# Tail of a four-layer kernel: the mixed rows' turns, z's quantisation and its rounding in other places, and two pairs of banks for gate and up products

**Profiler page.** The page is one execution under the profiler, slowest core; times in us unless marked ns, Lnnn a source line. Parts: engine busy times, 40 slices in busy tenths (PEclk is TensorE's granted clock), DMA queues, the critical chain, the costliest instruction groups (busy, mean ns, idle before and its releaser), DMA issues.

```text
span 2270.8 us, 26133 instructions
## 1 busy us (share of the span) xinstructions
PE 1779.2 (78%) x7332; PEld 1161.0 (51%) x7332; DVE 1659.6 (73%) x2800; ACT 1127.5 (50%) x1756; POOL 629.2 (28%) x447
## 2 busy tenths in 40 slices
PE   2121999987999999996969898888886477778875
PEld 1111887764444444444757776776674233333331
DVE  7798796886889999996554467676665367777774
ACT  6788212102777777774421142434212577777760
POOL 0211322484444444444412010010000023322322
PEclk9555999998999999998989899999997699999997
DMA  5633221124898777847110112221422611111111
GB/s 167 240 121 106 71 84 33 29 29 121 250 283 230 205 190 191 226 104 249 66 42 0 45 58 91 72 83 59 128 72 63 143 29 47 46 46 46 45 39 33
DMA packets 245755, 237.47 MB, mean 105 GB/s; under 512 B 98143, under 2 KB 173550, under 8 KB 245504
## 3 DMA queue, kind: packets, MB, share of 16 engines
q1 hardware_dynamic: 225616, 202.28, 29.5%
q0 software_dynamic: 20016, 33.73, 7.7%
HBM read 250.82 MB, written 73.73 MB: 143 GB/s over the span
## 4 chain that ended last, share of the span: by engine, by line
PE 34%; DVE 27%; issue 11%; DMA 11%; ACT 10%; POOL 3%; SPq 3%; ACTq 0%; DVEq 0%; POOLq 0%
PE bank L2207 10%; PE bank L2098 5%; PE bank L2222 4%; POOL slots L1964 2%; DMA wt<-in_L_ffn_w_dram 2%; PE bank L2112 2%; PE bank L891 2%; PE bank L865 2%; PE bank L869 2%; PE bank L2203 1%; DVE nf L1180 1%; PE bank L2134 1%; DMA zg<-zrow,slot_token 1%; DVE XT L1300 1%; DVE wv L1319 1%
## 5 line engine op out<-in xcount | busy, mean ns | idle before, releaser
L2207 PE MATMUL bank<-ring_all,zTs 128*128 x640 | 291.2, 598 | 5.9 <-issue 5.6
L2002 POOL DMA_INDIRECT acc<-oe,slot_token x80 | 139.9, 1749 | 229.6 <-ACT oe L1782 223.1
L2207 PEld LDWEIGHTS bank<-ring_all,zTs 128*128 128x128 f32 x640 | 116.0, 191 | 125.9 <-issue 125.7
L2222 PE MATMUL bank<-ring_all,hTs 128*128 x320 | 151.4, 595 | 2.0 <-DVE hTs L1483 1.9
L2280 PE MATMUL bank<-W1h,Zh 128*128 128x512 f32 x256 | 104.3, 407 | 26.9 <-DVE cwb L1568 15.1
L2280 PE MATMUL bank<-W0h,Zh 128*128 128x512 f32 x256 | 105.6, 412 | 20.3 <-DVE cwb L1568 10.6
L2055 PE MATMUL bank<-ident,sg 128*128 128x128 f32 x64 | 17.7, 433 | 118.8 <-DVE sg L1259 118.7
L2280 PE MATMUL bank<-W0l,Zh 128*128 128x512 f32 x256 | 103.5, 404 | 0.0
L2280 PE MATMUL bank<-W0h,Zl 128*128 128x512 f32 x256 | 103.4, 404 | 0.0
L865 PE MATMUL bank<-gT,mzT 128*128 128x512 bf16 x256 | 72.1, 407 | 39.9 <-ACT sl L759 39.9
L2280 PE MATMUL bank<-W1l,Zh 128*128 128x512 f32 x256 | 102.5, 400 | 0.0
(11 more groups left out here) (402 smaller groups left out, 5180.3 us busy)
## 6 DMA issues: line engine op xcount, KB each, us to landing
ring_all<-in_L_ffn_we_dram SPq DMA_DIRECT2D x240, 512.0 KB
wt<-in_L_ffn_w_dram SPq DMA_DIRECT2D x64, 256.0 KB
ratios<-ro SPq DMA_DIRECT2D x48, 256.0 KB, 3.1
acc<-zero SPq DMA_DIRECT2D x2, 4096.0 KB, 18.6
back<-acc SPq DMA_DIRECT2D x32, 256.0 KB
r<-ratios SPq DMA_DIRECT2D x32, 256.0 KB, 3.3
raw<-in_L_ffn_ws_dram SPq DMA_DIRECT2D x24, 256.0 KB, 3.3
ek<-fek SPq DMA_DIRECT2D x18, 256.0 KB, 3.8
```

The source lines that it names most:

```text
L2002: g.indirect_dma_start(out=accs[t % 2], out_offset=bass.IndirectOffsetOnAxis(ap=slot_token[:, t:t + 1], axis=0), in_=oe[t % 3][:, :], in_o ...
L2207: mm = pe.matmul(hbk[1][t % 2][:, :], zTs[t % 2][:, c, :], weights(c), start=(c == 0), stop=(c == C - 1))
L2222: mm = pe.matmul(obk[1 + t % 2][:, :], hTs[t % 2][:, m, :], weights(C + m), start=(m == 0), stop=(m == 1))
```

**Old kernel.**

| what | value |
|---|---|
| median of three runs | 2269.73 us (2268.09 to 2272.58) |
| the profiled execution | 2272.49 us, its span 2270.8 us |
| PE, PEld busy | 1779.2 us (78%), 1161.0 us (51%) |
| DVE, ACT, POOL busy | 1659.6 us (73%), 1127.5 us (50%), 629.2 us (28%) |
| granted TensorE clock | 0.905 over the span |
| 1870 to 2140 us: PE, DVE, ACT, POOL busy | 212.80, 209.75, 199.57, 80.37 of 270.00 us |

**Computes.**

```python
# every layer: x = x + ffn(cond(x, side, side, w, u, c)); the tail is layers 2 and 3
def cond(r, k, v, w, u, c):          # k = v = side: the ratio does not depend on x
    ...
    base = jax.nn.sigmoid(r.astype(jnp.float32)) * (num / jnp.maximum(den, 1e-08))
    out = base * (0.8 + 0.2 * tf)
    return out.astype(r.dtype)

def _L2_ffn_ref(x, w1, b1, w2, b2):
    def _act_quant(x):
        scale = 127.0 / jnp.clip(jnp.max(jnp.abs(x), axis=-1, keepdims=True), EPS, None)
        return jnp.clip(jnp.round(x * scale), -128.0, 127.0) / scale
    ...
    h = jax.nn.gelu(_bitlinear(x, w1, b1), approximate=False)
    return _bitlinear(h, w2, b2)     # quantised rows times ternary weights, plus a bias

def _L3_ffn_ref(x, w_gate, w_up, w_down):
    ...
    gate = _mx_linear(x, w_gate)     # rows rounded to small floats in blocks of 32
    up = _mx_linear(x, w_up)
    inter = jax.nn.silu(gate) * up
    return _mx_linear(inter, w_down)
```

**Change tried.** Four things are moved. TensorE turns the mixed rows of tile t+2 within the w2 products of pass t, after nine of the sixteen, and no longer at the head of pass t+1. VectorE quantises z after the second copy of the w1 products, ahead of the first maximum over a Gelu. ScalarE rounds z after the first Silu. Gate and up products of odd k go into the two banks of `bh`, those of even k stay in `bg` and `bu`; so each waits for the reader two back, and on odd k also for the last copies of the w1 products, and the first two w1 products wait for the last readers of the gate and up banks.

```diff
--- before.py
+++ after.py
@@ -638,10 +638,10 @@
                         at_least(v, s_qh, 2 * i)
                     hk = hh[:, k * D:(k + 1) * D]
                     v.scalar_tensor_tensor(hk, bh[k % 2][:, :], sb2[:, 4:5], b1b[:, k * D:(k + 1) * D], ALU.mult, ALU.add).then_inc(s_hv, 1)
+                    if k == 1 and "A" in stages:
+                        quantise_z()
                     if k:
                         gelu_max(k - 1)
-                    if k == 2 and "A" in stages:
-                        quantise_z()
 
                 gelu_max(HC - 1)
                 v.wait_ge(s_hm, HC * i + HC)
@@ -655,7 +655,7 @@
                         at_least(v, s_i8, 2 * d)
                     v.wait_ge(s_sl3, HC * d + k + 1)
                     v.wait_ge(s_up, HC * d + k + 1)
-                    v.tensor_tensor(it[:, k * D:(k + 1) * D], sl[k % 2][:, :], bu[:, :], ALU.mult).then_inc(s_gv, 1)
+                    v.tensor_tensor(it[:, k * D:(k + 1) * D], sl[k % 2][:, :], (bu, bh[1])[k % 2][:, :], ALU.mult).then_inc(s_gv, 1)
                 if "C" in stages and k == 0:
                     v.wait_ge(s_sg3, c + 1)
                     v.wait_ge(s_t5, c + 1)
@@ -744,19 +744,19 @@
                     act.wait_ge(s_hv, HC * i + k + 1)
                     hk = hh[:, k * D:(k + 1) * D]
                     act.activation(hk, hk, ACT.Gelu).then_inc(s_ge, 1)
-            if "A" in stages:
-                act.wait_ge(s_ca, CA * a + 3)
-                act.activation(tq[:, :], bz_t[:, :], ACT.Identity, bias=magic[:, 0:1], scale=stA[1 - slot][:, 2:3]).then_inc(s_mg, 1)
-                act.wait_ge(s_mg, a + 2)
-                at_least(act, s_t3, a)
-                act.activation(qz[:, :], tq[:, :], ACT.Identity, bias=magic[:, 1:2]).then_inc(s_qz, 1)
             if "D" in stages:
                 act.activation(warm[:, 1:2], magic[:, 0:1], ACT.Silu)
             for k in range(HC):
                 if "D" in stages:
                     act.wait_ge(s_gp, HC * d + k + 1)
                     at_least(act, s_gv, HC * d + k - 1)
-                    act.activation(sl[k % 2][:, :], bg[:, :], ACT.Silu).then_inc(s_sl3, 1)
+                    act.activation(sl[k % 2][:, :], (bg, bh[0])[k % 2][:, :], ACT.Silu).then_inc(s_sl3, 1)
+                if "A" in stages and k == 0:
+                    act.wait_ge(s_ca, CA * a + 3)
+                    act.activation(tq[:, :], bz_t[:, :], ACT.Identity, bias=magic[:, 0:1], scale=stA[1 - slot][:, 2:3]).then_inc(s_mg, 1)
+                    act.wait_ge(s_mg, a + 2)
+                    at_least(act, s_t3, a)
+                    act.activation(qz[:, :], tq[:, :], ACT.Identity, bias=magic[:, 1:2]).then_inc(s_qz, 1)
                 if "B" in stages and k < 2:
                     part = slice(k * HH, (k + 1) * HH)
                     act.wait_ge(s_hs, i + 1)
@@ -825,19 +825,25 @@
 
         def body(t, slot, stages):
             a, i, c, d, e = t + 1, t, t - 1, t - 2, t - 3
-            if "A" in stages:
-                pe.wait_ge(s_z2, a + 1)
+            def turn_mixed(n):
+                pe.wait_ge(s_z2, n + 1)
                 turn(lambda k: z2T[:, k, :], C, bz_t, ident, s_t1)
-                pe.wait_ge(s_xc, a + 1)
-                at_least(pe, s_xk, a)
-                at_least(pe, s_z3, c)
+                pe.wait_ge(s_xc, n + 1)
+                at_least(pe, s_xk, n)
+                at_least(pe, s_z3, n - 2)
                 turn(lambda k: xcol[:, k, :], C, bx, ident, s_t2)
+
+            more = "A" in stages and not (isinstance(a, int) and a == NT - 1)
+            if isinstance(t, int) and t == -1:
+                turn_mixed(0)
             for k in range(HC):
                 if "B" in stages:
                     if k == 0:
                         pe.wait_ge(s_e3, i + 1)
                         pe.wait_ge(s_wT, 16)
                     at_least(pe, s_hv, HC * i + k - 1)
+                    if "E" in stages and k < 2:
+                        at_least(pe, (s_sl3, s_gv)[k], HC * e + 4)
                     for q in range(C):
                         mm = pe.matmul(bh[k % 2][:, :], qzT[:, q, :], w1T[:, q, k * D:(k + 1) * D], start=(q == 0), stop=(q == C - 1))
                     mm.then_inc(s_hp, 1)
@@ -860,13 +866,17 @@
                 pe.wait_ge(s_e6, d + 1)
                 pe.wait_ge(s_wT, 16 * 4)
                 for k in range(HC):
-                    at_least(pe, s_sl3, HC * d + k)
+                    at_least(pe, s_sl3, HC * d + k - 1)
+                    if "B" in stages and k % 2:
+                        at_least(pe, s_hv, HC * i + 3)
                     for q in range(C):
-                        mm = pe.matmul(bg[:, :], mzT[:, q, :], gT[:, q, k * D:(k + 1) * D], start=(q == 0), stop=(q == C - 1))
+                        mm = pe.matmul((bg, bh[0])[k % 2][:, :], mzT[:, q, :], gT[:, q, k * D:(k + 1) * D], start=(q == 0), stop=(q == C - 1))
                     mm.then_inc(s_gp, 1)
-                    at_least(pe, s_gv, HC * d + k)
+                    at_least(pe, s_gv, HC * d + k - 1)
+                    if "B" in stages and k % 2:
+                        at_least(pe, s_hv, HC * i + 4)
                     for q in range(C):
-                        mm = pe.matmul(bu[:, :], mzT[:, q, :], uT[:, q, k * D:(k + 1) * D], start=(q == 0), stop=(q == C - 1))
+                        mm = pe.matmul((bu, bh[1])[k % 2][:, :], mzT[:, q, :], uT[:, q, k * D:(k + 1) * D], start=(q == 0), stop=(q == C - 1))
                     mm.then_inc(s_up, 1)
             if "A" in stages:
                 pe.wait_ge(s_qz, a + 1)
@@ -888,8 +898,13 @@
                 for q in range(F // P):
                     if q % HT == 0:
                         pe.wait_ge(s_e4, 2 * i + q // HT + 1)
+                    if q == HT + 1 and more:
+                        turn_mixed(a + 1)
                     mm = pe.matmul(bo[:, :], qhT[:, q, :], w2T[:, q, :], start=(q == 0), stop=(q == F // P - 1))
                 mm.then_inc(s_op2, 1)
+            elif more:
+                pe.wait_ge(s_e3, a + 1)
+                turn_mixed(a + 1)
 
         passes(pe, body)
```

**Estimate beforehand.** A chain through ScalarE's list was taken to bound each pass; gains of 3.5 us, taken as 3.2, over thirteen passes give 42 us. Forecast 2228 us, between 2212 and 2245, faster with chance 0.95.

**After the run.** The kernel now needs 2.4% less time.

The changed kernel takes 2216.34 us (2211.13 to 2217.29) against 2270.93 us: 54.6 us less, a ratio of 0.9756 with a 95% interval of 0.9737 to 0.9775; each is the median of four runs, the profiled one among them. The profiled execution took 2211.13 us, its span is 2209.4 us (before 2270.8).

What follows compares the result with a forecast made beforehand.

Steps and rivals of the forecast that it cites:

- the predicted sum: Steady tail: all gains together 3.5 us a pass, taken as 3.2 because new waits would fill some gaps.
- The bound: Steady tail: no engine full; a 28.0 us pass bound by a chain where ScalarE stands oftenest, always in list order.
- Turns and quantisation: Mixed rows turned within w2 products: 0.4 us a pass; z quantised while VectorE waits for a Gelu: 1.3 us.
- Banks and rounding: Before Silu: two bank pairs end ScalarE's idle, about 1.3 us a pass; rounding z later saves no work.
- Silu idle: ScalarE idles 14.1 us in ten passes before Silu, for gate products waiting for the one bank.
- an addition that comes sooner with the Silus: VectorE's addition, which the second sigmoid needs, comes sooner when the Silus do: 0.5 us a pass.
- The number of passes: Tail: thirteen passes hold all stages, 42 us in all; the shorter passes add little.
- The prediction's way to a slower kernel: Later Silus queue behind z's rounding, pass length stays, turns lengthen w2: 13 x 0.9 us more, 2281 us; slower 0.02.

**Why the kernel became faster, and where the prediction was right and wrong.**

The main cause: with the same work, a full pass of the tail went from 27.65 to 24.01 us in the mean, because ScalarE and VectorE no longer stand in their lists behind work that could run beside them. The place of one piece counted most: with z rounded ahead of the first Silu again, and all else of the change kept, the kernel took 2245.4 us instead of 2216.3. With z quantised late again (between the third and fourth copy of the w1 products) it took 2241.2, with the mixed rows turned at the head of the pass 2231.3, with one pair of banks 2231.2. These four losses add to 84 us and the whole gain is 54.6, so the parts are no sum: what one piece is worth depends on the others, and in three of the four runs (all but the one pair of banks) slow w2 products came on top.

One pass of before beside one of after, in four stretches of the timeline, and the mean gain of twelve passes. Lines of the pass before (start us, us, engine, line, work, [idle before]):

```profile
2090.79 1.14 ACT L768 ACTIVATE qh<-hh,magic 128x1024 bf16<-128x1024 f32 x1
...
2101.24 0.62 ACT L739 ACTIVATE sgk<-XT 128x512 f32 x1
...
2107.88 0.63 ACT L746 ACTIVATE hh<-hh 128x512 f32<-128x512 f32 x1 [1.95 <-DVE hh L640]
...
2111.99 1.82 PE L865 MATMUL bank<-gT,mzT 128*128 128x512 bf16 x4 [3.00 <-ACT sl L759]
...
2118.79 1.14 ACT L768 ACTIVATE qh<-hh,magic 128x1024 bf16<-128x1024 f32 x1
```

| stretch | before, us | after, us | gain | mean gain of twelve | predicted |
|---|---|---|---|---|---|
| last rounding of h to the addition of layer 2's result | 9.16 | 8.70 | 0.46 | 0.27 | 0.5 |
| addition to the sigmoid of layer 3 | 1.29 | 1.01 | 0.28 | 0.28 | 0.4 |
| that sigmoid to the fourth Gelu | 6.64 | 5.39 | 1.25 | 1.23 | 1.3 |
| fourth Gelu to the last rounding of h | 10.91 | 8.70 | 2.21 | 1.86 | 1.3 |

The pass of before is one of the long ones: behind 3.00 us without work TensorE was granted 0.53 of its full clock, and four gate products took 1.82 us. In passes where they took 1.03 us the last stretch was 10.44 us, so 1.74 us of its 2.21 are there without the slow products. That the predicted sum, 3.5 us, came near the mean of 3.64 us is in part luck: three terms came out smaller than predicted and the last larger.

- **The bound, right.** The prediction said that no engine was full and that a chain through ScalarE's list set the pass. With nearly unchanged busy times the pass lost 13%.
- **Turns and quantisation, right in mechanism and near in size** for one pass. The prediction counted 0.4 us for turning the mixed rows earlier and 1.3 us for quantising z in VectorE's wait; the stretches they stand in gave 0.28 and 1.23 us. Where the w2 products ran at full speed, taking them back cost 0.7 us a pass for the turns and 1.1 to 1.5 us for the quantisation. That their loss came to 15.0 and 24.8 us in the runs goes with the clock: in every second or third pass of these runs the w2 products were slow (with z quantised late 3.20 against 1.89 us for eight, with the turns at the head 4.76 against 3.40 us for fifteen).
- **Banks and rounding, wrong in the cause and too small.** The prediction gave the 1.3 us of Silu idle to the second pair of banks and said that the later rounding saves no work and only lets the first Silu and the bank's next product come sooner. The stretch it stands in gave 1.86 us, and most of it hangs on the rounding. Two pairs of banks with the early rounding took 2245.4 us, one pair with the early rounding 2248.8: the ratios to the kernel before, 0.9883 and 0.9895, have intervals that overlap. One pair with the late rounding took 2231.2 us, 17.6 us less than with the early one. By stretches, in passes that nothing else disturbed: with one pair the late rounding alone took the last stretch of the table from 10.44 to 9.1 us, the 1.3 us that the prediction gave to the banks. The second pair took that on to 8.70 and the first stretch from 9.15 to 8.70 us, where the prediction had 0.5 us for an addition that comes sooner with the Silus. With the early rounding the second pair also ended ScalarE's idle (8.68 us), but the first stretch grew to 10.4 to 11.9 us: the time came back there.
- **What the later rounding does.** VectorE has 2.66 us of work on layer 3 in its list between the first and the second product of Silu and up (2036.56 to 2039.22 in the run with the early rounding and two pairs). With the early rounding VectorE first waits 2.05 us for the first Silu, then does that work, while the second Silu is ready and TensorE waits for its bank. With the late rounding ScalarE rounds z in just that time. This is shown by the run with the early rounding in which VectorE did the part on layer 3's z ahead of the first product: 2218.5 us. So not the place of the rounding as such counts but that the two pieces run beside each other; two orders reach it. The Trainium skill, "Trainium Architecture — The Big Picture", section "What this means for kernel authors", says that one engine doesn't block another unless a semaphore is put between them; the trace agrees and shows the reach of such a wait: the work on layer 3 needed no Silu, and stood 2.05 us behind the wait for one.
- **The number of passes, wrong.** Thirteen passes that hold all stages, at 3.2 us, were to give 42 us, and the shorter passes little. By the lists only twelve passes hold all five stages, but thirteen stretches from sigmoid to sigmoid gave 47.4 us (43.7 and 3.7) at 3.6 us each, and the rest of the tail 4.4 us more. With the 51.8 us of the tail, some 3 us of the 54.6 are left, within what the stretch ahead of the tail differs by itself.
- **The prediction's way to a slower kernel did not come about.** It had the later Silus queue behind the rounding of z and the pass keep its length. They do queue; but the products for them were ready in two banks, and VectorE had other work.

How much of the 29 us that the early rounding costs is waiting and how much the lower clock that came with it is not fully separated. In that run the passes with w2 products near full speed (2.03 to 2.05 us for eight) still took 25.4 to 25.5 us, against 23.8 with the whole change, and those with slow ones (3.2 to 3.6 us) 26.0 to 27.0. So the slow w2 products explain only what lies above 25.4 us; but even in the passes of 25.4 us TensorE was at the lower clock ahead of w2 (granted 0.50 from 1914 to 1916 us). From 1870 to 2090 us the granted clock was 0.91 in that run and 0.99 with the whole change; one pair with the early rounding ran at 1.00 and its passes were as long (26.05 and 26.07 us).

**What to carry to other kernels.**

When two engines run fixed lists that wait for each other, look for the piece that stands behind a wait it does not need, and put it where the other engine is busy with its own such piece; either of the two lists can be the one that changes. A second buffer pays only as far as its readers come in time: here, with the early rounding, it removed ScalarE's idle and gave nothing clear of the noise (2245.4 against 2248.8 us); with the late one, when VectorE was free for the second product, 2216.3 against 2231.2 us. Parts of such a change are tried by taking each out of the whole as well as putting each in alone, for their gains do not add.

**What was not expected of the hardware.**

TensorE's clock fell again and again in a steady loop. With z quantised between the third and fourth copy of the w1 products, two passes running had almost the same matmuls in the 10 us ahead of w2 (6.27 and 6.33 us busy, with 2.17 us idle before the turn of layer 3's rows in both), and the w2 stretch was granted 0.57 in one and 1.00 in the next. What made the difference is not shown. (Start and end, length, then busy us of PE, PEld, DVE, ACT and POOL, granted clock, DMA share, GB/s.)

```profile
2016.00:2026.00 10.00, 6.27 (x44) 3.05 (x42) 9.05 (x17) 9.78 (x14) 2.37 (x3) 0.99 0.09 26
2026.40:2029.60 3.20, 3.12 (x9) 1.24 (x9) 2.78 (x3) 1.96 (x3) 2.27 (x1) 0.57 0.00 0
2042.00:2052.00 10.00, 6.33 (x45) 3.05 (x42) 9.04 (x17) 9.78 (x14) 2.36 (x3) 1.00 0.09 26
2052.10:2054.50 2.40, 2.17 (x13) 1.38 (x15) 2.23 (x2) 2.27 (x3) 2.40 (x1) 1.00 0.00 0
```

So an undone part cost twice: its own wait, and in some passes slow products. At the lower level, 1.2 GHz, the weight loads of the w2 products started 0.42 to 0.43 us apart (2046.36, 2046.78, 2047.21 in the run with two pairs of banks and z rounded ahead of the Silus); at 2.4 GHz four products of the same size took 0.86 us from the start of the gate products to that of the up products (2059.49 to 2060.35 in the same run), 0.215 us each. The Trainium skill, "TensorE: Matmul & The Clock Gate", section "Wait — 56ns, not 53.3ns?", gives 426.7 and 215.7 ns for 512 columns at the two levels; these rows agree.
